# VectorE's expert rounds written out one behind the other in place of a loop over two rounds

### What is the reference?

```
xn = (x - mean) * rsqrt(var + EPS) * bn_gamma + bn_beta      # over all 1792 tokens
q = (xn @ w_q.T).reshape(b, s, 2, NH, KD).transpose(2, 0, 1, 3, 4)
sim = einsum('pbnhd,hkpd->pbnhk', q, keys_p)                 # 2 x 8 heads x 32 keys
scores, idx = top_k(sim, 8)                                  # of each half and head
all_scores = scores[0][..., :, None] + scores[1][..., None, :]
sc, pk = top_k(all_scores.reshape(..., 64), 8)
indices = take_along_axis(all_idx, pk)                       # the chosen experts
hmid = sigmoid(sc) * gelu(einsum('bnd,bnhkd->bnhk', inputs, down[indices]))
out = einsum('bnhk,bnhkd->bnd', hmid, up[indices])
```

### What was edited?

The loop of three passes over two rounds becomes six rounds written out. The bodies of the rounds are the same instructions in the same order. What was a register's value in a wait is now a constant; the head of the loop, its branch back and the registers behind the waits are gone; VectorE's program gets longer by four rounds.

```
-            with dve.Fori(0, (DUOS - 1) // 2) as i:
-                ch.enter(i, 2 * (2 * (16 + 16 + 3 + 8 + 8) + 3 + 2 + 4 + U // V - 1))
-                for j in range(2):
-                    duo(2 * i + j)
-            ch.leave((DUOS - 1) // 2)
+            for i in range(DUOS - 1):
+                duo(i)
             parts(DUOS - 1)
             picks(DUOS - 1)
```

### Where does the old version spend its time?

How to read it: one execution, slowest core, us unless ns; L and a number is a source line. 1 busy time by engine, 2 the same in 40 slices (tenths; PEclk the granted TensorE clock), 3 DMA queues, 4 the chain that set the end, 5 groups by cost and what they waited for, 6 DMA issues and landing times.

```text
span 519.2 us, 14256 instructions
## 1 busy us (share of the span) xinstructions
PE 442.1 (85%) x5223; PEld 349.1 (67%) x5223; DVE 386.6 (74%) x1693; ACT 219.1 (42%) x415; POOL 141.5 (27%) x192
## 2 busy tenths in 40 slices
PE   1889999988999999999997953697978877797787
PEld 1667777764777876886785912376767676676777
DVE  2999999986554564655565579999799997999571
ACT  1554454576544453454456330425233422525240
POOL 1433333450000000000000015064463737182700
PEclk9999999999999999999999855758586775958587
DMA  8992000020066467456500000000000000000000
GB/s 227 224 210 74 0 0 0 2 82 1 8 184 166 121 163 189 122 138 188 147 3 1 1 1 1 0 4 11 4 11 4 11 1 2 11 1 11 4 11 11
DMA packets 8731, 30.51 MB, mean 59 GB/s; under 512 B 697, under 2 KB 4281, under 8 KB 8409
## 3 DMA queue, kind: packets, MB, share of 16 engines
q1 hardware_dynamic: 8680, 29.89, 22.7%
HBM read 28.97 MB, written 0.92 MB: 58 GB/s over the span
## 4 chain that ended last, share of the span: by engine, by line
PE 43%; DVE 43%; issue 7%; ACT 3%; DMA 1%; POOL 1%; DVEq 1%; SPq 0%; PEldq 0%; POOLq 0%; ACTq 0%
PE PS L1147 8%; PE PS L1165 8%; PE PS L1081 7%; DVE idx L880 7%; DVE AR L945 6%; PE PS L1155 5%; DVE val L884 4%; DVE pos L911 3%; DVE neg L720 2%; PE PS L1028 2%; PE PS L1301 2%; PE PS L994 2%; DVE best L904 2%; DVE b_hi L942 2%; DVE cand L891 2%
## 5 line engine op out<-in xcount | busy, mean ns | idle before, releaser
L1285 PE MATMUL PS<-b_hi,AR 128*128 128x16 f16 x896 | 54.6, 192 | 13.4 <-DVEq L947 13.4
L1285 PEld LDWEIGHTS PS<-b_hi,AR 128*128 128x128 f16 x896 | 53.9, 106 | 16.7 <-DVEq L947 16.7
L1286 PE MATMUL PS<-b_lo,AR 128*128 128x16 f16 x896 | 54.5, 192 | 0.0
L347 POOL TENSOR_TENSOR xn<-xn,cexp 128x1280 f16<-128x1280 f16 x14 | 33.5, 2392 | 77.1 <-DVE cand L891 68.8
L1286 PEld LDWEIGHTS PS<-b_lo,AR 128*128 128x128 f16 x896 | 54.0, 106 | 0.0
L1081 PE MATMUL PS<-KA,AR 125*128 125x125 f32 x384 | 46.8, 272 | 0.8 <-ACT AR L415 0.8
L1165 PE MATMUL PS<-AR 125*64 125x128 f32 x768 | 46.0, 277 | 0.0
L1147 PE MATMUL PS<-AR 128*64 128x500 f32 x192 | 43.8, 591 | 1.3 <-ACT XA L497 0.9
L1081 PEld LDWEIGHTS PS<-KA,AR 125*128 125x128 f32 x384 | 41.6, 141 | 4.7 <-issue 3.5
L787 DVE COPY AR<-PS 125x512 f32<-125x512 f32 x16 | 11.1, 692 | 44.8 <-PE PS L1155 44.8
L1165 PEld LDWEIGHTS PS<-AR 125*64 125x64 f32 x768 | 42.2, 138 | 2.0 <-issue 0.2
(11 more groups left out here) (146 smaller groups left out, 947.0 us busy)
## 6 DMA issues: line engine op xcount, KB each, us to landing
AR<-ctx SPq DMA_DIRECT2D x16, 1344.0 KB
AR<-ctx SPq DMA_DIRECT2D x16, 156.0 KB
KB<-pack_b SPq DMA_DIRECT2D x1, 1280.0 KB, 12.9
XA<-pack_q SPq DMA_DIRECT2D x1, 1024.0 KB, 4.8
KA<-pack_a SPq DMA_DIRECT2D x1, 965.0 KB, 6.9
XA<-x SPq DMA_DIRECT2D x4, 224.0 KB
out<-res SPq DMA_DIRECT2D x7, 128.0 KB, 1.8
XA<-zeros SPq DMA_DIRECT2D x2, 64.0 KB
```

The lines of the kernel that those rows point to most:

```text
L347: nc.gpsimd.tensor_tensor(h4, h4, cexp[:, :, t, :].rearrange("p c (h o) -> p c h o", o=1).to_broadcast([128, NCAND, NH, TOPK]), ALU.mult). ...
L1285: mm(o, pick_u[:, n, :], b_hi[:, :, n], start=True, stop=False)
L1286: last = mm(o, pick_u[:, n, :], b_lo[:, :, n], start=False, stop=True)
```

### What were the times without the change?

| | |
|---|---|
| timed executions, median of 3 | 521.06 us |
| the profiled execution, time | 520.97 us |
| the profiled execution, span | 519.2 us |
| VectorE busy | 386.6 us (74%) |
| TensorE busy (matmul) | 442.1 us (85%) |
| expert stage, first L884 to the end | 302.9 to 519.2 us |

### What was predicted before the run?

The prediction took VectorE to bound the expert rounds. Two holes of 5.08 us less 1.16 us given back made 3.92 us, plus 0.3 us for constants 4.2 us, from 520.97 to 516.8 us; range 514.2 to 519.2 us.

### Faster or slower?

Faster: a run takes 0.83% less time than it did.

The changed kernel takes 517.59 us in the median of six executions (515.28 to 518.54), the kernel before 521.71 us in the median of six beside it (520.82 to 522.73). The ratio is 0.9917, with a 95% interval of 0.9898 to 0.9936: 4.1 us or 0.8% faster. The changed file is three lines shorter ahead of TensorE's program, so L1285 becomes L1282, L1301 L1298, L1274 L1271, L1262 L1259.

A forecast was written before the change was run, and what follows sets the result against it.

The forecast's parts named there:

- What bounds: Expert rounds, 318.3 to 484.8 us: VectorE sets the pace, so time saved in its queue comes off the span.
- What the holes are: Between passes of VectorE's loop: holes of 2.63 and 2.45 us, the branch waiting for instructions no longer held.
- (1): Ends of VectorE's first two passes: removing the two branches back takes away 5.08 us.
- (2): Third and fifth rounds: without a hole ahead, L891 overlaps GpSimd's L347 and the rounds lengthen, giving back 1.16 us.
- (3): VectorE's waits between L945 and L884: constants for registers save 0.3 us, bounds 0 to 1.2 us.
- (4): VectorE's four further rounds of program: instructions are fetched in sequence without stopping it, cost 0.
- rival C: Written-out rounds: instructions come late at 1.27 us a packet, 529.5 us if all ten are late; chance 0.04.
- The sum: Whole kernel: 3.92 us from the six rounds plus 0.3 us for constants, 4.2 us less, giving 516.8 us.
- rival B: Tail behind the rounds: TensorE's clock gives gain back, 518.3 us one group worse, 519.8 two; chance beyond one group 0.08.
- Rival A: Between passes: holes are other waits and stay, or a branch costs only 0.2 us; 520.3 us, chance 0.07.

The follow-up runs named there:

- the shortened product: The changed kernel with GpSimd's product L347 done for only 2 of the 20 candidates; one execution took 512.90 us.
- the folded loop: The changed kernel with its six rounds put in a loop of one pass, whose waits came out as constants; 515.64 us, ratio 0.9903.
- the small loops: The changed kernel with a two-pass loop over one semaphore increment at both places where the kernel before branched back; 515.49 us in one execution.
- the kernel with the later candidates: Against the changed kernel with VectorE's attention loops also written out: tile 0's four L891 put behind all eight L880; 518.2 us, ratio 0.9924.

### Why was the prediction right?

**What bounds.** The changed kernel's rounds got 4.57 us shorter, and the time 4.1 us. That the pace is VectorE's holds; TensorE's wait before the spread grew from 13.4 to 15.9 us over the six rounds.

**What the holes are.** Shown. They follow the branch (two at two rounds a pass, one at three, none written out). The lost time lies between the branch and its target's first instruction, with a packet fetched in it. And they vanish when the body is short enough to be held, although there are then five branches. One reading of the rows was too coarse: of the two packets around each branch the first starts with the branch and is missing at the holes of the other kernels; one packet goes with one hole.

The Trainium skill, Runtime: NRT & Kernel Launch, section Instruction fetch mechanics, describes the stall as one on a transfer of the target page. By that rule the runs agree in kind. The section gives the engines other than TensorE a store of 32 KiB, 512 instructions, refilled in blocks of 16 KiB, 256 instructions. For the blocks the measurement decides: the packets of queue 14 are 8 KB, and in the written-out rounds ten of them came for 1192 recorded instructions, one for 119. The size of the store is neither shown nor excluded by the runs. The body of 355 instructions was fetched anew in each pass, but a pass brought five packets (352.19 to 387.31 us), which at 119 is an estimate of some 600 instructions, so what stands behind the branch was fetched too. How much is held was not measured.

**(1) The branches, 5.08 us.** Right: no idle time between L918 and L884 in any round. Strictly it is 0.16 us more: where L884 follows directly it also starts 0.08 us before L918's end, and the prediction's 27.23 us for the two rounds in front of a branch run to that end. So its 162.63 us counts 2 x 0.08 us too much.

**(2) Given back, 1.16 us.** The two rounds grew by 0.42 and 0.52 us, with the 0.08 us of the shorter gap taken off already, so by 0.50 and 0.60: 1.10 us. That its cause is the overlap of L891 with L347 was read from two rows; the shortened product and the first L891's end, 0.08 us after L347's in every round, show it.

**(3) Constants, 0.3 us.** The term was too small: 0.44 to 0.36 us, six times, 0.48 us. It was inside its bounds of 0 to 1.2. The unit price was put at 0.05 because a tile's inside showed no difference. The difference shows only behind the blocking wait at L945.

**(4) Longer program, 0.** Right: ten packets, no new gap. Nothing of rival C came. Its price of 1.27 us a packet was half of what the runs show, since a hole of 2.5 us takes one packet; all ten late would have been 25 us.

**The sum.** 162.3 us were forecast for the six rounds (162.63 less 0.3), 161.98 measured, 162.07 and 161.84 in two further profiles. The 0.35 us between them are in the main the 0.16 us of (1) and the 0.18 us that (3) was short. The rounds gained a little more than forecast and the tail, which the forecast left as it was, gave a little back; that 4.1 us came out so near to 4.2 is partly luck.

**The tail, rival B.** From the last L918's end to the end of the span: 34.98, 34.91 and 35.83 us in three profiles of the changed kernel, 34.38 in the one of before. That is 0.5 to 1.5 us longer, in the direction of B; the longest is just under the 35.9 us that the prediction had named as B's sign. The other kernels without holes have 33.9 to 35.5 us, and the shortest of them is the folded loop, which has nearly the changed kernel's program. So the tail differs by 2 us between executions of nearly one program, and with one profile of the kernel before the change's own part in it can't be told.

What differs is TensorE's granted clock, as B had it. The last two groups of sixteen L1301 (L1298 in the changed kernel) took 3.51 and 1.95 us before, at a granted clock of 0.56 and 1.00. In the execution with 35.83 us they took 3.78 and 2.70, at 0.50 and 0.71, and in the folded loop 3.11 and 1.95, at 0.64 and 1.00. The first group of the tail went the other way, from 3.44 us at 0.55 to 2.20 at 0.89, and it bought nothing: TensorE then waited 2.5 us for VectorE before the last spread. So B's rule that each group which changes sides is worth 1.5 us of the time was too simple for the first two groups.

**Rival A's other half**, the price of 0.2 us for a branch as in the small loop, is right for a loop that is held and in which nothing hides the branch: 0.2 us at each of the small loops. In the loop of one round L918 hides it.

### What carries over to other kernels?

Look for idle time of an engine at the seam of its hardware loop, and compare it with the same two instructions inside a pass; the releaser that a profile names there can be a bystander. If the body is too long to be held, either write the loop out or make the body shorter: here one round a pass, with five branches back in place of two, was worth nearly as much as writing everything out. And when a hole is closed, ask what ran beside it undisturbed: two engines that had missed each other now meet, and moving the one that suffers can make the next one suffer more.

### What did the runs show of the hardware?

- VectorE fetched this loop's body anew in every pass at 355, 438 and 656 instructions, and held it at 220 and 295, where three packets came for six passes. From the branch to the first instruction of the head it takes 2.70 to 2.99 us in the long bodies, alike for all three lengths, and 0.22 to 0.27 us in the short ones. The visible hole is 2.4 to 2.7 us, since L918 covers the start.
- The loop of one pass came out with constants (no register operation in the trace of its rounds), so it is no means to test register waits.
- Two kinds of VectorE's instructions stood until a running product of GpSimd was over. The first L891 ended 0.08 us after L347 in every round of the changed kernel (0.79 us long in place of 0.20), and the 16-bit shift L926 ended 0.05 us after L357 in all rounds but the first, where no L357 runs. It took 0.18 us alone, 0.31 to 0.38 in the rounds, 1.36 in the kernel with the later candidates, and 1.58 behind the rounds of the kernel before.
- Executions of one and the same kernel differ ahead of the expert stage: in the changed kernel the last L706 of self-attention started at 103.0, 103.1 and 101.5 us, and the first L884 at 304.45, 304.52 and 301.84. The cause was not found.
